# Expert layers of a four-layer model: norm, gates and experts in one block, experts as one unrolled stream

### What does this kernel compute?

```python
# layer norm (mean 0, variance 1 over the 128 features), then per layer:
# layer 0: 8 experts, hidden 512, top 2 by logit as a 0/1 mask, silu, bias 2
logits = x @ gw.T + gate_b
out = sum_i mask_i * (silu(x @ W1_i.T + b1_i) @ W2_i.T + b2_i)
# layer 1: 6 experts, hidden 256, softmax over the top 2, gelu, bias 2
# layer 2: 8 experts, hidden 64, and a shared one; gates sigmoid, top 2, divided by their sum; gelu, bias 2
# layer 3: 16 experts, hidden 128, and a shared one; gates sigmoid, top 8 of score + bias, divided by their sum
h = silu(x @ w_gate_i) * (x @ w_up_i)
out = sum_i gate_i * (h @ w_down_i)
```

### What was edited?

`layer_norm`, `gates` and `experts` of a mixture become one function and one block. The logits are taken from the centred values, and multiplied with the reciprocal root afterwards (`take_logits`), so that their matmuls stand beside the chain of the root. The gates are computed in two halves of 16 token tiles: the first ahead of the experts, the second between the units of the first chunk. The turning of the gates is done chunk by chunk inside the stream, with bf16 operands; the fp32 copy of the gates is made on GpSimd. The loop over chunks is gone: the units of all chunks are one straight stream, in which the next chunk's first units are issued before the last ones of this chunk have been summed. The addition of y to x stands on DVE behind the second unit of the next chunk. Cut to its core:

```diff
-def gates(nc, S, f, h):
-            for t in range(NT):
-                last = nc.tensor.matmul(logits[:, t, :], h[:, t * P:(t + 1) * P], f.router, start=True, stop=True)
...
-            with pe.Fori(0, NB) as c:
-                for step in range(U + LAG):
...
+            def route(c):
+                for t in range(c * TC, c * TC + TC):
+                    last = nc.tensor.matmul(logits[t // HN][:, t % HN, :], h[:, t * P:(t + 1) * P], f.router, start=True, stop=True)
+                last.then_inc(f.logits_done, 1)
...
+            def turn(c):
+                pe.wait_ge(f.parts_done, 1 + c // (NB // 2))
+                if c >= 1:
+                    pe.wait_ge(f.turned_copied, c)
+                for t in range(TC):
+                    last = nc.tensor.matmul(turned[:, t, :], parts[:, c * TC + t, :], S.ident_b[:, :],
+                                            start=True, stop=True)
+                last.then_inc(f.turned_done, 1)
...
+            route(0)
+            route(1)
+            pe.wait_ge(S.ln_rstd, call + 1)
+            pe.wait_ge(S.setup_step, 6)
+            nc.tensor.matmul(root_turned, root_parts[:, :], S.ident_b[:, :], start=True, stop=True
+                             ).then_inc(S.ln_turned, 1)
+            route(2)
+            pe.wait_ge(S.ln_rows, call + 1)
+            spread_root(0)
+            spread_root(1)
+            route(3)
+            spread_root(2)
+            spread_root(3)
+            for c in range(NB // 2, NB):
+                route(c)
+            for c in range(NB // 2, NB):
+                spread_root(c)
+
+            free = f.multiplied if gated else f.activated
+            for n in range(NB * U + LAG):
+                if n < NB * U:
+                    c, u = divmod(n, U)
+                    unit = f.units[u]
+                    if n < HR:
+                        pe.wait_ge(S.ln_normed, base + 8 + (2 * n + 2 if gated else n + 1))
+                    else:
+                        pe.wait_ge(free, n - HR + 1)
...
+                if n >= LAG:
+                    c, u = divmod(n - LAG, U)
+                    if u == 0 and c == 0:
+                        pe.wait_ge(f.logits_read, 2)
+                    elif u == 0:
+                        pe.wait_ge(f.added, c)
+                    pe.wait_ge(f.scaled, n - LAG + 1)
+                    nc.tensor.matmul(y[:, :], f.units[u].w2, s[:, (n - LAG) % R, :], start=(u == 0),
+                                     stop=(u == U - 1 and f.b2 is None)).then_inc(f.used, 1)
...
+                    if u == TURN_AT and c + 1 < NB:
+                        turn(c + 1)
...
+            def scale(n):
...
+                nc.vector.tensor_tensor(s[:, n % R, :], (m if gated else a)[:, n % R, :], spread[:, k % 2, :],
                                         ALU.mult).then_inc(f.scaled, 1)
...
+                if u == 1 and c >= 1:
+                    add(c - 1)
...
+            for c in range(NB // 2):
+                normalise(c)
+            take_logits(0)
+            for k in range(RANKS):
+                rank_step(0, k)
+            for c in range(NB // 2, NB):
+                normalise(c)
+            take_logits(1)
+
+            for n in range(NB * U):
+                if gated:
+                    dve.wait_ge(f.activated, n + 1)
+                    nc.vector.tensor_tensor(m[:, n % R, :], a[:, n % R, :], hid[:, 2 * (n % 2) + 1, :],
+                                            ALU.mult).then_inc(f.multiplied, 1)
+                    if n >= 1:
+                        scale(n - 1)
+                else:
+                    scale(n)
+                if n < U:
+                    for k in range(PER * n, min(PER * n + PER, RANKS)):
+                        rank_step(1, k)
+            if gated:
+                scale(NB * U - 1)
+            add(NB - 1)
```

More of the change, by code:

```diff
@@ L239, in _, with mixture @@
                 build_selectors(nc, S, pool)
-def gates(nc, S, f, h):
+def mixture(nc, S, f):
+    if f.kind == "mask":
+        normalise_weights(nc, S, f)
     E, EG, K, kind = f.E, f.EG, f.K, f.kind
[L246 to L279, removed]
-            for t in range(NT):
-                last = nc.tensor.matmul(logits[:, t, :], h[:, t * P:(t + 1) * P], f.router, start=True, stop=True)
[L282 to L367, removed]
@@ new lines, in mixture, with sb, ps, half @@
+    RANKS = E + 13
+    PER = -(-RANKS // U)
+    TURN_AT = LAG + 1
+    call = S.ln_calls
+    S.ln_calls += 1
+    pending, clears, primes = S.pending, S.clears, S.primes
+    S.pending, S.clears, S.primes = [], [], []
+    S.n_cleared += len(clears)
+    n_cleared = S.n_cleared
+    base = NB * call
+    h = S.h
+    with ExitStack() as ctx:
+        def sb(name, shape, dt=F32):
+            return ctx.enter_context(nc.sbuf_tensor(f"{f.name}_{name}", shape, dt))
+        def ps(name, shape):
+            return ctx.enter_context(nc.psum_tensor(f"{f.name}_{name}", shape, F32))
+        gates_b = sb("gates_b", [96, T], BF16)
+        gates_f = sb("gates_f", [96, T]) if f.b2 is not None else None
+        sq = [sb(f"sq{k}", [P, L]) for k in range(2)]
+        root_parts, root_rows = sb("root_parts", [P, 96], BF16), sb("root_rows", [96, P], BF16)
+        root_part, root_rest = sb("root_part", [P, NT], BF16), sb("root_rest", [P, NT])
+        std, v, rstd = sb("std", [P, NT]), sb("v", [P, NT]), sb("rstd", [P, NT])
+        lg, score, key = sb("lg", [P, NT, E]), sb("score", [P, NT, E]), sb("key", [P, NT, E])
+        beats = sb("beats", [P, NT, E, E], BF16)
+        rank, picked = sb("rank", [P, NT, E]), sb("picked", [P, NT, E])
+        top, total = sb("top", [P, NT]), sb("total", [P, NT])
+        gate, rest, part = sb("gate", [P, NT, EG]), sb("rest", [P, NT, EG]), sb("part", [P, NT, EG], BF16)
+        parts = sb("parts", [P, NT, 96], BF16)
+        a, s = sb("a", [P, R, L]), sb("s", [P, R, L])
+        m = sb("m", [P, R, L]) if gated else None
+        hid = ps("hid", [P, 4, L])
+        spread = ps("spread", [P, 2, L])
+        y = ps("y", [P, L])
+        turned = ps("turned", [96, TC, P])
+        ring = hid
+        var, root_turned = spread[:, 0, 0:NT], spread[0:96, 0, P:2 * P]
+        logits = [bank[:, 0:HN * E].rearrange("p (t e) -> p t e", e=E) for bank in (spread[:, 1, :], y)]
+        block = ctx.enter_context(nc.Block())
+        def half(n):
+            return slice(n * HN, n * HN + HN)
+        def wide(col, n):
+            return col[:, half(n)].rearrange("p (t o) -> p t o", o=1).to_broadcast([P, HN, E])
+        def rows(vec):
+            return vec.rearrange("p (o e) -> p o e", o=1).to_broadcast([P, HN, E])
+        def last_of(k):
+            return k // G * U + groups[k % G][-1]
+        if pending:
+            @block.sync
+            def _(sp):
+                if clears:
+                    sp.wait_ge(S.cleared, n_cleared)
+                for to, what, sem in pending:
+                    sp.dma_start(to, what).then_inc(sem, 16)
@@ new lines, in means, with variances @@
+            def means(c):
+                pe.wait_ge(S.ln_centered, base + c + 1)
+                nc.tensor.matmul(ring[:, c % 4, :], S.mean_w[:, :], S.x[:, chunk(c)],
+                                 start=True, stop=True).then_inc(S.ln_mean, 1)
+            def variances(c):
+                pe.wait_ge(S.ln_squared, base + c + 1)
+                for t in range(TC):
+                    last = nc.tensor.matmul(var[:, c * TC + t:c * TC + t + 1], sq[c % 2][:, t * P:(t + 1) * P],
+                                            S.mean_w[:, 0:1], start=True, stop=True)
+                last.then_inc(S.ln_var, 1)
@@ new lines, in route, with spread_root @@
+            def route(c):
+                for t in range(c * TC, c * TC + TC):
+                    last = nc.tensor.matmul(logits[t // HN][:, t % HN, :], h[:, t * P:(t + 1) * P], f.router, start=True, stop=True)
+                last.then_inc(f.logits_done, 1)
+            def spread_root(c):
+                pe.wait_ge(S.ln_normed, base + c + 1)
+                for t in range(TC):
+                    last = nc.tensor.matmul(ring[:, c % 4, t * P:(t + 1) * P], S.sel[:, c * TC + t, :],
+                                            root_rows[:, :], start=True, stop=True)
+                last.then_inc(S.ln_spread, 1)
@@ new lines, in turn @@
+            def turn(c):
+                pe.wait_ge(f.parts_done, 1 + c // (NB // 2))
+                if c >= 1:
+                    pe.wait_ge(f.turned_copied, c)
+                for t in range(TC):
+                    last = nc.tensor.matmul(turned[:, t, :], parts[:, c * TC + t, :], S.ident_b[:, :],
+                                            start=True, stop=True)
+                last.then_inc(f.turned_done, 1)
+            for c in range(4):
+                means(c)
+            for i in range(NB // 2):
+                variances(2 * i)
+                variances(2 * i + 1)
+                if 2 * i + 4 < NB:
+                    means(2 * i + 4)
```

(195 more changed lines are left out.)

77 lines of the change are left out of this document (19 added, 58 removed).

### What did one profiled run look like?

The page is one execution under the profiler, slowest core; times in us unless marked ns, Lnnn a source line. Parts: engine busy times, 40 slices in busy tenths (PEclk is TensorE's granted clock), DMA queues, the critical chain, the costliest instruction groups (busy, mean ns, idle before and its releaser), DMA issues. The chain is left out here.

```text
span 4086.8 us, 47209 instructions
## 1 busy us (share of the span) xinstructions
PE 3332.5 (82%) x12501; PEld 1551.7 (38%) x12573; DVE 2558.7 (63%) x3976; ACT 1825.8 (45%) x2833; POOL 1194.8 (29%) x1006
## 2 busy tenths in 40 slices
PE   5499986999997599967797688888888768469998
PEld 2122225444444255443443233333333344444443
DVE  6788864333346577644433699999999743644444
ACT  2066651444435255523233677677677323212221
POOL 3211110000002222200000699999999600200000
PEclk7699996999998699978799899989888869779999
DMA  3222210000001432100000333334333110000000
GB/s 99 66 70 61 62 35 11 0 0 0 0 16 54 115 100 86 55 26 0 0 0 22 124 146 139 139 137 155 135 145 145 62 39 2 0 0 0 0 0 21
DMA packets 112260, 231.83 MB, mean 57 GB/s; under 512 B 27461, under 2 KB 82138, under 8 KB 94618
## 3 DMA queue, kind: packets, MB, share of 16 engines
q1 hardware_dynamic: 108026, 228.54, 16.7%
q0 software_dynamic: 4096, 1.59, 0.2%
HBM read 191.98 MB, written 34.87 MB: 56 GB/s over the span
## 5 line engine op out<-in xcount | busy, mean ns | idle before, releaser
L946 DVE TENSOR_REDUCE a_top<-a_sc 128x1 f32<-128x512 f32 (+3 forms) x1024 | 545.2, 585 | 162.7 <-PE a_sc L823 92.3
L1876 DVE TENSOR_TENSOR_SCAN a_g<-a_decay,a_drive 128x512 f32<-128x512 f32 x512 | 588.3, 1202 | 35.0 <-ACT a_drive L1796 34.9
L1939 POOL TENSOR_TENSOR a_g<-a_g,a_spread 128x1024 f32<-128x1024 f32 x256 | 599.9, 2361 | 28.1 <-DVE a_g L1876 27.9
L904 ACT ACTIVATE a_prob<-a_st 128x1024 f32<-128x1024 f32 (+2 forms) x512 | 419.2, 862 | 312.4 <-PE a_st L840 195.2
L455 DVE TENSOR_TENSOR f_s<-f_a,f_spread 128x512 f32<-128x512 f32 x392 | 268.1, 688 | 433.6 <-ACT f_a L440 268.1
L1656 PE MATMUL a_y<-a_g,ident 128*128 128x512 f32 x1024 | 494.7, 624 | 54.5 <-POOL a_g L1939 52.0
L422 PE MATMUL f_y<-f_s,f_w 128*128 128x512 f32 x784 | 401.2, 598 | 21.1 <-DVE f_s L455 20.5
L415 PE MATMUL f_hid<-h,f_w 128*128 x784 | 403.7, 600 | 6.2 <-PEq L246 6.2
L820 PE MATMUL a_sc<-a_k,a_q 96*128 96x512 bf16 (+3 forms) x1024 | 308.5, 357 | 35.4 <-DMA a_k<-a_k_rows 33.1
L1780 ACT ACTIVATE a_decay<-a_delta,a_capped_a 128x512 f32<-128x512 f32 x512 | 332.0, 711 | 6.5 <-DVE a_g L1876 5.8
L1656 PEld LDWEIGHTS a_y<-a_g,ident 128*128 128x128 f32 x1024 | 201.4, 202 | 341.9 <-issue 245.0
(11 more groups left out here) (330 smaller groups left out, 4922.5 us busy)
## 6 DMA issues: line engine op xcount, KB each, us to landing
a_spread<-a_bc_rows SPq DMA_DIRECT2D x128, 1024.0 KB, 4.6
a_q<-a_q_rows SPq DMA_DIRECT2D x192, 96.0 KB
a_pv_rows<-a_pv_sb SPq DMA_DIRECT2D x64, 256.0 KB, 2.1
a_k<-a_k_rows SPq DMA_DIRECT2D x288, 32.0 KB
a_k<-a_k_rows SPq DMA_DIRECT2D x288, 16.0 KB
a_num<-a_pv_rows SPq DMA_DIRECT2D x16, 256.0 KB, 3.7
a_q_rows<-p_qp SPq DMA_DIRECT2D x24, 128.0 KB
a_q_rows<-a1q_qp SPq DMA_DIRECT2D x24, 128.0 KB
```

The source lines that it names most:

```text
L904: nc.scalar.activation(prob[w % 2][:, j, 0:width(kp)], st[:, j % 2, 0:width(kp)], ACT.Exp, scale=a.scale).then_inc(s.exp_done, 1)
L946: nc.vector.tensor_reduce(top[:, t, n:n + 1], sc[:, slot(4 * n + t) % 3, 0:w], AX.X, ALU.max).then_inc(s.maxed, 1)
L1876: nc.vector.tensor_tensor_scan(g[:, n % 8, k, way], decay[:, n % 4, k, way], drive[:, k, way], 0.0, ALU.mult, ALU.add).then_inc(scanned, 1)
L1939: nc.gpsimd.tensor_tensor(g[:, n % 8, :, :], g[:, n % 8, :, :], spread[:, pair % 4, 2 + n % 2:3 + n % 2, :].to_broadcast([P, H2, L]), ALU. ...
```

### How long did it take before?

| | |
|---|---|
| median of 3 runs | 4094.62 us |
| profiled execution / its span | 4088.9 us / 4086.8 us |
| busy: PE, DVE, ACT, POOL | 3332.5, 2558.7, 1825.8, 1194.8 us (82%, 63%, 45%, 29%) |
| granted TensorE clock, mean | 0.885 |
| stretch 600 to 726 us (before the experts of layer 0) | PE busy 78.31 of 126.00 us, clock 0.62 |
| stretch 726 to 1190 us (experts of layer 0) | PE busy 456.31 of 464.00 us, clock 1.00 |
| stretch 3607 to 3681 us (norm and gates of layer 3) | PE busy 39.79, DVE 42.91 of 74.00 us, clock 0.61 |
| stretch 3681 to 4084 us (experts of layer 3) | PE busy 384.62 of 403.00 us, clock 1.00 |
| one activation of layer 3 (L440) | 597 ns |
| one multiplication of the experts (L455, L462) | 688 ns |

### What was expected?

The experts were taken as bound by TensorE, leaving gains only before them and at loop turnover. Sum: 4094.6 - 114 (before the experts) - 15 (turnovers) + 8 (layer 3) + 5 (ranks) = 3979 us, 3962 to 3998 in 8 of 10 cases.

### Did it help?

Change in run time: -2.4%.

The changed kernel takes 3995.32 us, the median of 4 runs (3988.52 to 4000.23), against 4094.58 us before (4088.14 to 4098.94): 99.3 us less. The ratio is 0.9758, with a 95% interval from 0.9735 to 0.9780. The profiled execution of the changed kernel took 3999.98 us.

A forecast was written before the change was run, and what follows sets the result against it.

The forecast's parts named there:

- the stretch ahead of the experts: Before the first expert matmul: gains of 31 us in layer 3 and 28, 28 and 27 in the others, together 114 us.
- half of the ranks: Before layer 3's experts: half of DVE's ranks, given as some 15 of the 26 us, leave this path.
- half of the logits: Before layer 3's experts: logits of half the tokens, out of 13.80 us of logits, run beside the root's chain.
- all turns but one: Before the experts: all turns of the gates but one leave this path; no separate size given.
- Loop turnover in layers 0 to 2: Between chunks: 1.4 us lost in layer 1's loop, stream keeps about 0.15, turn costs 0.5; 5 us gained per layer, 15 in all.
- layer 3's stream: Layer 3's turnovers: addition behind unit 2's multiplications, wait about 2.8 us; 0.7 worse, with the turn 1.2, 8 us over seven.
- The start of the streams: First chunks: the second half's ranks cost some 5 us, chiefly the long reduction in layer 3.
- The rival, slow issue of the straight code: Straight code eight times as long issues slower: 0.5 us on 528 units, 264 us back, near 4240 us; chance of slower 0.03.

### Why was the prediction right, and where it was off?

The forecast was 3979 us, 3962 to 3998, and faster; 3995.32 us lies near the upper end.

**Main cause of the outcome.** The kernel is faster because the stretch ahead of the experts became 113.6 us shorter over the four layers, by the two traces: half of the ranks, all turns of the gates but the first and part of the logits left it, and three blocks became one. The forecast said 114 us (31 in layer 3, 28, 28 and 27 in the others; measured 32.4, 26.1, 27.4 and 27.7). With the second half's ranks and all turns put ahead of the experts again and the logits behind the norm, all inside the one block, the kernel took 4054.15 us: 58.8 of the 99.3 us came back by the medians, 70 us by the ratios to the kernel before.

**What made it up.** The forecast let half of the logits (6.9 of 13.8 us a layer) run beside the root's chain, and took half of the ranks and all turns but one off the path. Measured singly, as delays of the first second-product, the turns in the stream were worth 33.7 us, the hidden half of the ranks 20.5 us (14.8 in layer 3), and the logits beside the root's chain 13 us (5.2, 4.2, 1.9 and 1.9), half of what the forecast had in mind. From the norm's first matmul to that product the change saves 105.7 us (25.9, 25.1, 25.3 and 29.5); with all three undone 41 us of it remained. Some 14 us of these are waits at the borders of the blocks: in the trace before TensorE waited 2.18 us ahead of the logits in each of layers 1 to 3, and 2.02, 2.07, 2.12 and 1.28 us ahead of the first expert matmul in layers 0 to 3, each time for its own sequencer, and the one block has no such wait there. The other 27 us, to which the first half's ranks beside TensorE's other logits and the bf16 turns may belong, no run separated.

**Loop turnover in layers 0 to 2: right in sum, not by layer.** Forecast 15 us of gain, 5 in each layer; measured 7 x (1.12 + 0.94 + 0.34) = 16.8 us, which is 7.8, 6.6 and 2.4. Layer 1's chunks went from 24.19 to 23.25 us. That the sum comes so near is in part luck. In layer 2 the addition holds TensorE for 0.52 us at each turnover of the straight stream, which the forecast didn't see. And it gave no cause for the loss in the loop: TensorE's one wait in a looped chunk of these layers (1.10, 1.01 and 0.79 us) stood behind a load of ACT's table of 1.28 us, which the loop repeated in each pass and the straight stream doesn't; the section on hardware shows the rows.

**The step that was mis-sized: layer 3's stream.** The forecast foresaw that the addition, placed on DVE behind two multiplications that begin with unit 2's activation, holds TensorE, put the wait at 2.8 us, and charged 1.2 us for each of seven turnovers against the old loop, 8 us. (It called both multiplications unit 2's; the second is unit 1's, by the gate. Its terms, 0.3 + 0.6 + 3 x 0.69, make 3.0 and not 2.8.) The wait is there, 2.60 us each time, and a chunk at full clock is 1.00 us longer, 7 us in all. What the forecast left out is the clock: behind three of the seven waits TensorE ran at half speed for a few microseconds, which made those chunks 53.76, 52.36 and 52.18 us instead of 50.67 and cost another 6.3 us. So this term was 13.3 us instead of 8. With the addition alone moved ahead of the multiplications the stream of layer 3 fell from 416.6 to 390.8 us, 7 us below the looped kernel, and the whole kernel took 3978.39 us.

**The start of the streams: too small.** For the second half's ranks inside the first chunks the forecast gave 5 us; the streams of layers 0 to 3 changed by a further -0.1, 2.7, 2.4 and 5.6 us, 10.6 us together, which is what is left of them without the turnovers and the low clock. How it divides among the ranks, the first turn and the first matmuls no run separated for all layers; with the second half's ranks put ahead, layer 3 took 4.8 us less from its first second-product on. In layer 3 the long reduction held TensorE 2.5 us, as foreseen, and the first matmul pair there took 2.07 us instead of 1.02: TensorE had idled 9.89 us ahead of it, and the granted clock had stood at 0.50 through this idle time.

**The rest.** -113.6 - 16.8 + 13.3 + 10.6 gives -106.5 us, the change of the stages concerned. The medians differ by 99.3 us. The 7 us between are left open: in the traces, stages whose code is the same differ by more than that (17.9 us). Against the forecast the front, its largest term, came out within 1 us; the turnovers of the first three layers were 2 us better, layer 3's 5 us worse, the rest of the streams 6 us worse, and these 7 us come on top: 16 us in all.

**The rival, slow issue of the straight code: did not happen.** The forecast named it as the strongest way to a slower kernel, at 0.5 us a unit. With the addition moved, TensorE was busy 48.00 of 48.00 us in a stretch of layer 3's straight stream.

### What carries over to other kernels?

- Ahead of a stream that one engine bounds, count the round trips between engines, not only their work: a turn cost 1.41 us there and 0.28 us between the units of the stream.
- When a loop is unrolled to hide its turnover, look where the old loop's last action lands in each engine's order. Here an addition of 0.69 us behind two other multiplications of its engine cost 2.8 us each time; ahead of them TensorE didn't wait for it at all.
- When a loop's turnover costs time, look at each engine's first instruction of a pass. Here it was a load of ACT's table, 1.28 us each time.
- A short pause of TensorE can cost more than its length, as the clock can fall behind it: here one pause of 2.60 us took the place of two shorter ones, and cost up to 3.1 us more than its length.

### What did the runs show of the hardware?

**The clock behind a pause.** In the changed kernel's layer 3 seven pauses of 2.60 us differ in nothing that the timeline shows, yet behind three the granted clock fell to 0.50 and behind four it stayed at 1.00. Four more kernels of this case kept the seven pauses of 2.60 us, and there the clock fell behind 2, 4, 2 and 4 of them. With the addition moved the pauses were gone, and it never fell in these chunks. The looped kernel paused in shorter pieces at each turnover (1.01 and 0.61 us, with matmuls between) and never lost the clock there. The Trainium skill, "TensorE: Matmul & The Clock Gate", section "What's actually happening", says that the clock gate's window runs freely, so that the same kernel meets it in another phase from run to run. The trace agrees: 3 of 7 in one run, and 2 or 4 of 7 in the others.

**ACT's tables in a loop.** The looped kernel loaded ACT's table of the activation function anew in each pass, though the function never changed within the loop. These are groups of instructions by line (count, busy us, mean ns, idle before and its releaser), before and then after:

```profile
L440 ACT ACT_TABLE_LOAD x32 | 41.1, 1283 | 130.1 <-PE f_hid L415 91.1 <-PE f_hid L412 38.9
```

```profile
L466 ACT ACT_TABLE_LOAD x4 | 5.1, 1283 | 0.1
```

The 32 loads became 4. Each stood at the head of a chunk, between its first hidden rows and their activation, as in layer 1 before:

```profile
2042.05 1.28 ACT L440 ACT_TABLE_LOAD   x1 [3.72 <-PE f_hid L415]
2043.34 1.84 ACT L440 ACTIVATE f_a<-f_hid,f_b 128x512 f32<-128x512 f32 x3
...
2044.89 1.13 PE L422 MATMUL f_y<-f_s,f_w 128*128 128x512 f32 x2 [1.01 <-DVE f_s L455]
```

TensorE's wait of 1.01 us ends with the multiplication behind this activation, and it is the only one in the chunk; in layers 0 and 2 it is 1.10 and 0.79 us. The load is longer than each of these waits. So I estimate that they would go with the load alone, 20 us over seven turnovers of three layers; the unrolled stream, which also carries the turns, gained 16.8 us there. No run took the loads out of the loop, so this is read from the trace and not shown by an experiment. In layer 3 TensorE waited 1.01 us ahead of the load and 0.61 us behind it, so there it cost 0.61 us of a chunk at most. The Trainium skill, "ScalarE: Activation LUTs", section "What ACT_TABLE_LOAD costs", gives about 1283 ns for the load itself, and the trace agrees.

**The same code at another clock.** Layer 1's attention, unchanged, took 758.1 and 762.1 us in two traces of the kernel before, and 771.9, 779.6, 761.9, 770.4, 766.7 and 769.9 us in six of changed kernels. This is its second stretch of 48 us, in the kernel before and in the changed one: the same part of the program at a different granted clock.

```profile
1248.03:1296.03 48.00, 33.47 (x125) 18.25 (x124) 36.26 (x112) 30.41 (x127) 11.88 (x15) 0.85 0.11 32
```

```profile
1213.79:1261.79 48.00, 34.72 (x117) 19.06 (x116) 33.00 (x104) 27.19 (x114) 10.32 (x13) 0.74 0.10 28
```

The eight traces fall into two courses. The three with clock 0.85 in this stretch (both of the kernel before, and the one with the ranks put ahead) took 758.1 to 762.1 us; the five with 0.72 to 0.76 took 766.7 to 779.6 us. The changed kernels stand in both courses, so it isn't settled whether the change makes the slower course likelier or whether both kernels draw from one range. It is why stages, and not only spans, were compared here.
